# Writing out TensorE's loop over 51 pairs of tiles in a cross-network kernel

### What is the reference?

```python
B, D, L = (16384, 4096, 6)
x0 = inputs
def step(x, wb):
    wi, bi = wb
    xw = jnp.matmul(x, wi)          # one number for each row
    x_new = x0 * xw + bi + x
    return (x_new, None)
x, _ = jax.lax.scan(step, inputs, (w, b))
return x
```

### Which lines change?

The hardware loop in TensorE's program becomes a Python loop, so that its body is emitted 51 times. The waits, which compared semaphores against a value computed from the loop's register, are then against constants. The body, with its matmuls and their order, stays as it is.

```diff
             for u in range(1, HEAD):
                 single(u)
 
-            with pe.Fori(1, n_pairs + 1) as n:
+            for n in range(1, n_pairs + 1):
                 pe.wait_ge(dots_spread, n * G + (HEAD - 1) * G)
                 for c in range(PIECES_OF_PAIR):
                     pe.wait_ge(blocks_ready, n * PIECES_OF_PAIR + c + 1)
```

### Where does the old version spend its time?

One profiled execution on the slowest core, in us unless ns is written; L12 is line 12 of the kernel. 1 busy time (PEld: TensorE's weight loads), 2 busy tenths in 40 slices (PEclk: granted clock), 3 DMA queues, 4 the chain that ended last, 5 costly groups with the idle time before them and its releaser, 6 DMA issues.

```text
span 1277.3 us, 22775 instructions
## 1 busy us (share of the span) xinstructions
PE 790.4 (62%) x10394; PEld 739.8 (58%) x10394; DVE 1167.0 (91%) x652; ACT 109.5 (9%) x390; POOL 4.3 (0%) x17
## 2 busy tenths in 40 slices
PE   7677666666556556656566556565666457676661
PEld 3666656656456556556566556565565457675561
DVE  5999999998898988989989889899999999999893
ACT  2000000000000000000000000000000011111110
POOL 1000000000000000000000000000000000000000
PEclk9777787777877877877777787777777877778766
DMA  9999999999999999999999999999999999999994
GB/s 369 427 399 432 430 431 432 431 431 430 432 430 433 428 433 429 432 429 432 431 432 430 431 430 431 432 431 431 431 431 430 431 428 429 428 427 428 427 412 172
DMA packets 37480, 537.74 MB, mean 421 GB/s; under 512 B 4192, under 2 KB 4192, under 8 KB 4800
## 3 DMA queue, kind: packets, MB, share of 16 engines
q1 hardware_dynamic: 37296, 536.89, 98.7%
q10 hardware_dynamic: 144, 0.30, 0.1%
HBM read 268.73 MB, written 268.44 MB: 421 GB/s over the span
## 4 chain that ended last, share of the span: by engine, by line
DMA 58%; DVE 33%; issue 4%; PE 2%; SPq 1%; ACTq 0%; ACT 0%; DVEq 0%
DMA tiles<-in_r_inputs_dram 48%; DVE tiles L285 17%; DVE blocks L261 16%; DMA out_dram<-tiles 9%; DMA tiles<-in_L_rec_b_dram 1%; PE dots L363 1%; SPq L155 1%; DVE scale L273 0%; PE strips L353 0%; PE dots L405 0%; ACTq L202 0%; PE scratch L343 0%; ACT spread L219 0%; PE turned L374 0%; DVEq L48 0%
## 5 line engine op out<-in xcount | busy, mean ns | idle before, releaser
L405 PE MATMUL dots<-blocks,weights 128*64 128x128 f32 x6528 | 554.7, 349 | 308.6 <-DVE blocks L261 308.5
L405 PEld LDWEIGHTS dots<-blocks,weights 128*64 128x64 f32 x6528 | 526.6, 185 | 329.0 <-DVE blocks L261 328.8
L261 DVE STREAM_TRANSPOSE blocks<-tiles 128x2048 f32<-128x2048 f32 x256 | 576.1, 2288 | 76.5 <-issue 65.5
L285 DVE SCALAR_TENSOR_TENSOR tiles<-tiles,scale,c_low 128x2048 f32<-128x2048 f32 x129 | 299.1, 2319 | 0.9
L285 DVE SCALAR_TENSOR_TENSOR tiles<-tiles,scale,scratch 128x2048 f32<-128x2048 f32 x129 | 299.8, 2325 | 0.0
L363 PE MATMUL dots<-blocks,weights 128*64 128x64 f32 x3328 | 148.8, 273 | 52.4 <-DVE blocks L261 45.3
L363 PEld LDWEIGHTS dots<-blocks,weights 128*64 128x64 f32 x3328 | 144.9, 187 | 56.6 <-issue 56.4
L219 ACT ACTIVATE spread<-dots,group_mask 128x128 f32<-128x128 f32 (+1 forms) x308 | 82.3, 350 | 1038.8 <-PE dots L405 849.9
L374 PE MATMUL turned<-layer_sel,spread 128*128 128x8 f32 x512 | 71.0, 262 | 93.1 <-ACT spread L219 93.1
L374 PEld LDWEIGHTS turned<-layer_sel,spread 128*128 128x128 f32 x512 | 64.3, 194 | 109.3 <-issue 80.4
L229 ACT ACTIVATE growth<-turned,ones 128x16 f32<-128x16 f32 (+1 forms) x77 | 20.9, 271 | 81.9 <-PE turned L374 81.9
(11 more groups left out here) (24 smaller groups left out, 11.6 us busy)
## 6 DMA issues: line engine op xcount, KB each, us to landing
tiles<-in_r_inputs_dram SPq DMA_DIRECT2D x128, 2048.0 KB, 30.3
out_dram<-tiles SPq DMA_DIRECT2D x127, 2048.0 KB, 25.9
out_dram<-tiles SPq DMA_DIRECT2D x4, 512.0 KB, 7.0
tiles<-in_L_rec_w_dram ACTq DMA_DIRECT2D x1, 96.0 KB
tiles<-in_L_rec_b_dram ACTq DMA_DIRECT2D x4, 24.0 KB
tiles<-in_L_rec_b_dram ACTq DMA_DIRECT2D x1, 96.0 KB
```

The source lines that it names most:

```text
L261: nc.vector.transpose(blocks[:, p % PLACES, :], source).then_inc(blocks_ready, 1)
L285: done = nc.vector.scalar_tensor_tensor(out=tile[:, at], in0=tile[:, at], scalar=scale[:, u % 2, t, L - 1:L], in1=c, op0=ALU.mult, op1=ALU ...
L405: last = nc.tensor.matmul(dots[at:at + KM * Q, :, :, :], weights[:, c * CH // Q + k:c * CH // Q + k + KM, :], place[:, :, k * Q:(k + KM) * Q],
```

### How fast was the old version?

| what | value |
|---|---|
| time, median of 3 runs | 1280.3 us (1279.85 to 1280.86) |
| profiled execution, its own time / its span | 1279.0 us / 1277.3 us |
| VectorE (DVE) busy | 1167.0 us, 91% |
| TensorE matmuls (PE) / weight loads (PEld) busy | 790.4 us, 62% / 739.8 us, 58% |
| idle time of PE before the matmuls of line 405 | 308.6 us, of it 308.5 us ended by DVE's transposes |
| ScalarE busy | 109.5 us, 9% |
| DMA in all | 537.74 MB, mean 421 GB/s |
| data queue q1 | 536.89 MB, 98.7% of 16 engines |
| instruction queue q8 / q14 | 0.46 MB in 28 packets / 0.10 MB in 12 packets |
| granted TensorE clock, mean | 0.774 of full speed |
| chain that ended last | DMA 58%, DVE 33%, issue 4%, PE 2% |

### Did it help?

The edit hardly moved the run time (-0.21%).

The straight program takes 1277.39 us (median of 8 runs, 1274.55 to 1278.74) against 1280.28 us before (8 runs, 1278.08 to 1281.35). The ratio is 0.9979, with a 95% interval of 0.997 to 0.9989: faster by 0.2%. Forecast was 1285 us, slower by 0.4%. The profiled execution took 1278.74 us, the longest of the eight; its span is 1277.0 us, against 1277.3 us in the profiled execution of before. The two traces are therefore nearly equal in length, and the difference of the medians does not show in them: what follows from the two traces is why nothing became slower, not why the median fell.

What follows compares the result with a forecast made beforehand. The prediction took the loop to be bound by its DMA engines: nothing gained by removing TensorE's loop, 5 us added for fetching 0.88 MB more instructions, hence 1285 us, range 1281.5 to 1290.5.

Steps and rivals of the forecast that it cites:

- TensorE's loop is off the path: In the loop, TensorE idles 308.6 us before its matmuls, so the branch back is hidden and removing it brings nothing.
- The amount of traffic: On TensorE's instruction queue, 50 further copies of the loop body add about 0.88 MB of fetches.
- traffic over full engines moves the end: While the loop runs, added instruction packets share full DMA engines with the data and cost 5 us.
- The displacement: In the loop, 0.88 MB of instruction packets displace data on the DMA engines: estimates 3.1, 5.3 and 9 us, 5 taken.
- The prediction's rival: In the loop, added packets only fill gaps between data packets; time stays at 1281 us, within 0.2% (chance 0.20).
- the slower tail shows the price of fetches: Tail loads are 10.02 us apart against 9.83 in the loop: 0.18 us per body, 9 us for 50 bodies.
- The other estimate taken from the tail: The tail's data queue moved 1.0% less, 2.0 us for 0.34 MB of fetches; scaled to 0.88 MB, 5.3 us.

### Why was the prediction wrong?

The forecast was 1285 us, from 5 us for fetching 0.88 MB more instructions over DMA engines that are full, and nothing for the loop's own instructions. Measured were 1277.39 us against 1280.28 us, 0.9979 (0.997 to 0.9989); to a gain of over 0.2% the prediction gave a chance of 0.04. The main cause of the slowdown's absence: the added fetches fall on DMA engines that are ahead of the one on which every transfer ends (13.4 to 16.5 us ahead near 1000 us), so they delay no load. On top of that comes a small gain, 0.15 to 0.2%, whose cause is open.

**That TensorE's loop is off the path held, as far as the traces show.** Taking it out changed small waits only. Timeline of the kernel before, one turn (start, duration, instruction, idle before and its releaser):

```profile
585.19 1.05 PE L374 MATMUL turned<-layer_sel,spread 128*128 128x8 f32 x8 [1.32 <-ACT spread L219]
...
586.28 0.27 ACT L229 ACTIVATE growth<-turned,ones 128x16 f32<-128x16 f32 x1 [1.22 <-PE turned L374]
...
591.37 0.20 DVE L273 TENSOR_TENSOR_SCAN scale<-growth,cw 128x6 f32<-128x6 f32 x2
```

and of the kernel after:

```profile
585.44 1.06 PE L374 MATMUL turned<-layer_sel,spread 128*128 128x8 f32 x8 [1.25 <-ACT spread L219]
...
586.53 0.27 ACT L229 ACTIVATE growth<-turned,ones 128x16 f32<-128x16 f32 x1 [1.15 <-PE turned L374]
...
591.61 0.20 DVE L273 TENSOR_TENSOR_SCAN scale<-growth,cw 128x6 f32<-128x6 f32 x2
```

A wait against a constant instead of a register's value saves TensorE 0.07 us a turn, but VectorE takes the result 5 us later. With three pairs to a turn, so two thirds of the branches gone and the register instructions kept, the kernel took 1279.24 us, ratio 0.9996 (0.9987 to 1.0005).

**The amount of traffic held.** 0.88 MB were forecast; the instruction queue moved 0.87 MB more, 53 packets of 16 KB. The Trainium skill, "Runtime: NRT & Kernel Launch", section "Instruction fetch mechanics", says that instructions come in blocks of 16 KiB over the sequencer's own DMA queue; TensorE's packets agree, while GpSimd's moved in packets of 8 KB. The same section gives TensorE 128 KiB of instruction memory, and warns that a taken branch whose target is outside the current window of two blocks forces a fetch. The traces bear out the size and not the two blocks: a loop body of three pairs, about 52 KB, was not fetched anew in 17 turns (0.49 MB on the queue in all), and one of 25 pairs, about 440 KB, was (1.38 MB).

**That traffic over full engines moves the end is the step that failed.** The displacement itself was sized nearly right: by 1000 us the data queue was 1.90 MB behind, worth 4.4 us. But the share of busy engines, 100.7% while the pairs run, is a mean over sixteen, and a 2 MB transfer has landed when the slowest of the sixteen has finished; the trace has one landing mark for each engine. In the kernel before one engine lands alone, the others 13.4 to 16.5 us ahead of it at 1000 us. TensorE's fetches took some 7 us from the lead of eight of them and nothing from the last. Loads were issued within 0.3 us of before near 616, 1107 and 1207 us, and the displaced bytes were moved in the last 57 us, where the engines' share rose from 64.3% to 72.4%. The counterpart suggests what a fetch costs where it does fall on the last engine: with the loop kept and 0.44 MB of added instructions on GpSimd, whose queue by the marks uses that engine and one more, the kernel took 1298.5 us, ratio 1.0159 (1.0145 to 1.0173). Half the bytes cost some 20 us, more than the 17 us that all those packets took, and in the slow stretch data packets took longer too (0.572 us on average, 0.545 in the kernel before), so the engine they fall on is not the whole price. The prediction's rival, that the packets only fill gaps, gave nearly the right time (1281 us) for a reason that the traces do not show: the engines had a lead, not gaps.

**That the slower tail shows the price of fetches failed too.** Loads are 10.02 us apart in the tail and 9.83 us in the loop, and the tail is where the kernel before fetches. With the tail's program made a loop the fetches were gone and the loads still 9.96 us apart, the kernel at 1278.64 us, ratio 0.9989 (0.998 to 0.9998). A third of the difference at most was the fetches', and perhaps none: the straight program, whose tail fetches, has its loads 9.93 to 10.0 us apart there. The other estimate taken from the tail, 1.0% less data moved, was a true reading of bytes moved, which is not a reading of when loads land.

**The gain of 0.15 to 0.2% was not foreseen.** It is hardly an accident of the runs: the straight program gave 0.9979, 0.9985 and 0.9984 in three sittings, each interval below 1, and the kernel before against itself 1.0005 (0.9996 to 1.0014). Some runs say that it follows the fetches. A loop of 25 pairs and two turns, fetched as often as the straight program and with its register instructions in place, gave 0.9983 (0.9973 to 0.9993); a loop of three pairs, not fetched anew, gave 0.9996 (0.9987 to 1.0005). With GpSimd's instructions added to both, the straight program is even 8 us the faster (1290.65 against 1298.5 us). Others speak against it. With the tail's program made a loop, and so fewer fetches than before, the ratio was 0.9989 (0.998 to 0.9998), and the median fell by 1.06 us, with two turns by 0.99 us. The intervals of all three loops overlap; the two turns ran on another chip than the other two, and differ from the three pairs in branches too (two turns against 17). So this is a hint and no proof, and what the register instructions or branches bring is not ruled out. How fetches on eight engines could help the last one is open. That engines held back leave more to the last one would fit the profiled execution of the straight program with a span of 1273.5 us, where the last engine kept within 12.3 us of the others; that was not tried by itself. Other pairs of profiled executions do not show the gain: 1277.0 us after against 1277.3 before, 1276.9 against 1276.2 in a second pair, and 1279.5 us for the two turns.

### What carries over to other kernels?

Here a transfer ended with the slowest of its DMA engines, so a mean share of 100% did not price added traffic. Ask on which engines it falls and how far they are ahead of the one that lands last, and look at the sixteen landing marks of one transfer, one for each engine, late in the run. In a stream that ends in a drain with idle engines, as here, bytes delayed on the engines that are ahead can be made up there at no cost. Writing out TensorE's loop cost nothing here, while 13,872 added waits on GpSimd, with half as many bytes fetched, cost 1.6%.

### What did the runs show of the hardware that was not expected?

- One DMA engine falls behind the others steadily: its mark is 2.5 us after the fifteenth at 300 us, 8.8 us at 700 us and 13.4 us at 1000 us in the kernel before, the foremost 16.5 us by then. With one pair or three pairs to a turn and nothing on GpSimd the other traces show the same (12.6 to 14.8 us at 1000 us); with the straight program or two turns the nearest is 0.4 to 5.5 us ahead there. That it is always the same engine is inferred from the steady growth, since the marks carry no engine's number.
- Instruction queues differ in their engines and packets. TensorE's is in packets of 16 KB (about 0.95 us each) and, by the marks, spread over about eight engines that are not the last one; GpSimd's is in packets of 8 KB (0.31 us) on what the marks suggest are two engines, the last one among them.
- TensorE holds a loop body of about 52 KB without fetching it again; one of about 440 KB is fetched on each turn (TensorE's instruction queue moved 0.49 MB against 1.38 MB in all).
- With GpSimd's fetches and the other engines about 20 us ahead of the last, the rate fell to 403 GB/s at 840 to 1060 us (88.74 MB in 220 us), from 430 GB/s in the kernel before (94.59 MB). The share of the sixteen fell only from 100.6% to 99.0%; the mean time of a data packet rose by 5%, from 0.545 to 0.572 us. So engines without work are the smaller part of the loss.
